# Loading the experts' table in the first band's beats, and shifting the experts, the turning back and the second normalisation by some beats

## The chip, the cores and the metric

The kernel runs on one core of a Trainium2 chip. The metric is the device time of one execution in microseconds (us), the median of several runs; less is better.

## The reference

A metaformer block on x of shape (4, 56, 56, 128) in float32. First a normalisation over the channels, an involution (a 7x7 convolution whose kernel is generated at each pixel, one for each of 16 groups of 8 channels) and a residual; then a second normalisation, a mixture of 8 experts of which each token uses its two likeliest, and a residual.

```python
def conv(x):                                  # on the normalised x
    r = relu(batch_norm(x @ w_reduce))        # 128 -> 32 channels
    kgen = (r @ w_span + b_span).reshape(B, H, W, G, 49)
    patches = ...                             # 7x7 neighbourhood of each pixel
    return einsum('bhwgk,bhwkgc->bhwgc', kgen, patches).reshape(B, H, W, C)

def ffn(t):                                   # on the normalised tokens
    probs = softmax(t @ gate_w + gate_b)
    top2_vals, top2_idx = top_k(probs, 2)     # weight 0 for the other experts
    return sum(w_e * (gelu(t @ W1[e] + b1[e]) @ W2[e] + b2[e]) for e in range(8))

x = x + conv(layer_norm(x))
out = x + ffn(layer_norm(x))
```

## The kernel before

The image is cut into 7 bands (NC) of 8 rows. Every engine has a program of its own that runs through the same numbered beats, 64 to a band (BEATS), and does at each beat what a list of beat numbers says: n is the band and o the beat in it, Q the channel group of 32 channels (four to a band, 16 beats each) and j the beat in that group. The order of work on each engine is thus written by hand; across engines only semaphores hold it. There are two bands' worth of beats more than bands, since a band's experts run one band later and its results come back two bands later.

The convolution of a band: for each group and each strip of two rows (t counts the strips), TensorE (PE) multiplies the neighbourhoods `win` by the generated kernels `kb` (apply, L1171, at j = 0, 2, 4, 6), VectorE (DVE) takes the result out of PSUM as `conv` (take_conv, L814) before the next apply may start (there is one bank for it), PE transposes it back (turn_back, L1181, at j = 3, 5, 7, 9), and DVE adds it to the rows `t_row` (add_back, L825, j = 6, 10). At odd beats PE generates the kernels of the next group (L1137), and ScalarE (ACT) copies them to `kb` (L651).

The neighbourhoods come through a padded copy `xpad` in DRAM. Rows are loaded four at a time (a unit u, two units to a band): load_x (L350) brings them to `xs`, DVE takes their moments (moments1, L770 to L785), GpSimd (POOL) makes the inverse root (rstd1, L536), ACT normalises (apply1), put_xn (L363) writes them to `xpad` in 28 small strided DMAs, and load_window (L380) reads a strip's neighbourhoods, 112 x 1792 floats, for one half of the channels into one of five buffers.

At a band's end DVE takes the moments of the finished rows (moments2), POOL the inverse root (rstd2, L547 and L549), ACT normalises to `tn` (apply2, L666), PE transposes it (turn_tn, L1194) and computes the gate (L1202). Then DVE finds the two best experts of each token and counts tokens by expert (`cum`, L907), PE adds the counts over the partitions (rank, L1212 and L1213), and DVE works out each token's place in the list sorted by expert.

POOL then writes the tokens to their places in `xrows` in DRAM with 32 indirect DMAs (scatter, L558, beats SCATTER of the next band). The sorted list has 35 tiles (NT) of 128 rows. From beat START of the next band on, at nine beats of each 16 (VISITS), a visit handles one tile: PE transposes (L1230), multiplies by W1 (L1239) and W2 (L1249); DVE copies the tile's expert from `table` to `staged` (L965) and takes the result (`yo`, L974); SP stores it to `yrows`. POOL fetches the results with 32 indirect DMAs (gather, L572, beats GATHER of the band after), DVE adds each, weighted, to `t_row` (mix, L986), and SP stores the output.

SyncE (SP) issues nearly all the other DMAs, in the order of its program; an issue whose semaphore is not there yet holds all behind it. Ahead of its beats it loads the constants, the first units, the experts' weights into `table` (L456 to L463) and writes zeros to the two `xrows` (zero_rows, L429), which padding rows of the sorted list need.

Of the kernel before, what the change touches and what calls it, by code (L numbers as in the profile page):

```python
# [14 lines left out]
def metaformer_kernel(nc, x, w_reduce, gamma, beta, mean, var, w_span, b_span,  # L15
                      gate_w, gate_b, W1, b1, W2, b2, out):
    B, H, W, C = x.shape
# [50 lines left out]
    def pair_turned(n, i):  # L68

        if i == SLOTS - 1:  # L70
            return (n + 1, 0) if n + 1 < NC else None
        return (n, i // 2 + 1) if i % 2 == 0 and i // 2 + 1 < PAIRS else None

# [12 lines left out]
    with ctx:  # L86
# [253 lines left out]
        def _(sp):  # L340
# [89 lines left out]

            load_x(0)
# [23 lines left out]
            tab = table[:, :].rearrange("p (e k) -> p e k", e=E)  # L455
            sp.dma_start(tab[:, :, 0:HID], W1.rearrange("e d h -> d e h")).then_inc(expert_loaded, 16)  # L456
            for f in range(2):
                sp.dma_start(tab[:, :, HID + f * C:HID + (f + 1) * C],
                             W2[:, f * 128:(f + 1) * 128, :].rearrange("e p c -> p e c")).then_inc(expert_loaded, 16)
            sp.dma_start(tab[:, :, 2 * HID + 2:ROW], b2.partition_broadcast(128)).then_inc(expert_loaded, 16)  # L460
            with nc.allow_non_contiguous_dma(reason="2048 bias values, once"):
                for f in range(2):
                    sp.dma_start(tab[:, :, 2 * HID + f],  # L463
                                 b1[:, f * 128:(f + 1) * 128].rearrange("e p -> p e")).then_inc(expert_loaded, 16)
            zero_rows()

            for beat in range(BEATS * (NC + 2)):
                n, o = divmod(beat, BEATS)
                if n < NC:
# [27 lines left out]
                if o == 62 and 0 <= n - 2 < NC:  # L497
                    store_out(n - 2)
                if o == 63 and n + 1 < NC:
                    load_t(n + 1)  # L500
# [4 lines left out]
        def _(pool):  # L505
# [76 lines left out]
            for beat in range(BEATS * (NC + 2)):  # L582
# [19 lines left out]
        def _(act):  # L602
# [127 lines left out]
            for beat in range(BEATS * (NC + 2)):  # L730
# [9 lines left out]
                if live:  # L740
# [7 lines left out]
                    if o in (35, 37, 39, 41) and 2 * n + 4 < UNITS:  # L748
                        apply1(2 * n + 4, o - 35, o - 33)
                    if o in (59, 61):  # L750
                        take_tnT(n, (o - 59) // 2)
                    if o in (57, 58):
                        apply2(n, o - 57)
                    if o in (61, 62):
                        apply2(n, o - 59)
                    if o == 63:
                        take_tnT(n, 2)
                if 0 <= n - 1 < NC:
                    if o == 1:
                        take_tnT(n - 1, 3)  # L760
                    if o == 3:
# [4 lines left out]
        def _(dve):  # L766
# [275 lines left out]
            for beat in range(BEATS * (NC + 3)):  # L1042
# [9 lines left out]
                if live and j in (6, 10):  # L1052
                    add_back(Q, (j - 6) // 4)
# [4 lines left out]
                if live:  # L1058
# [5 lines left out]
                    if o in (50, 51) and 2 * n + 5 < UNITS:  # L1064
                        moments1(2 * n + 5, (o - 50,))
                    if o in (54, 55):
                        moments2(2 * n, (o - 54,))
                    if o in (58, 59):
                        moments2(2 * n + 1, (o - 58,))
                    if o == 63:  # L1070
                        logits(2 * n)
                if 0 <= n - 1 < NC:
                    if o == 2:
                        logits(2 * n - 1)
                        soft_max(n - 1)
                    if o == 4:
# [274 lines left out]
```

## Time and profile before

| what | value |
|---|---|
| three runs | 1500.9, 1506.64, 1513.45 us; median 1506.64 |
| profiled execution | 1503.03 us, of which span 1501.3 |
| PE busy | 969.7 us (65%) |
| DVE, ACT, POOL busy | 494.5 (33%), 553.6 (37%), 488.4 (33%) |
| mean granted clock of PE | 0.749 of full |
| DMA | 144.02 MB, 96 GB/s over the span |

No engine is busy all the time; PE is the busiest. Shares over the whole span mix stages with different limits, so the rows below are read stage by stage: one middle band, band 0, one band's end and the tail.

### The profile page before, as it was taken

The numbers are of one execution on the slowest core, as the hardware profiler recorded it, in microseconds if no ns is written. First come the engines' busy times: TensorE is split into PE (matmuls) and PEld (weight loads), VectorE is DVE, ScalarE is ACT, GpSimd is POOL, SyncE is SP. The second block draws the span as 40 slices with busy tenths as digits, with TensorE's granted clock in tenths as the row PEclk, the third lists the DMA queues.
The fourth block names the chain that finished last, engine by engine and source line by source line (L and its number), as shares of the span: only waits on it lengthen the run. The fifth ranks groups of instructions, "written<-read, shape, count | busy, mean of one in ns | idle before, by whom it ended". The sixth has DMA issues, their size and how long they took to land.

```text
span 1501.3 us, 29680 instructions
## 1 busy us (share of the span) xinstructions
PE 969.7 (65%) x11249; PEld 845.3 (56%) x11249; DVE 494.5 (33%) x1612; ACT 553.6 (37%) x1198; POOL 488.4 (33%) x536
## 2 busy tenths in 40 slices
PE   2674781889377784686955869648786486644550
PEld 1563671778266683575844758547675485633440
DVE  6011330354033442333422334312353133522432
ACT  4341440566144262442622526314362141511230
POOL 3000126010713316234252252431424325174425
PEclk9575765898588786786876977768897687766685
DMA  5676521553252543425424264232452212222222
GB/s 137 131 230 129 116 49 41 127 134 71 79 131 61 128 102 81 120 74 132 105 78 110 76 144 105 72 90 76 103 127 75 74 49 59 72 61 76 79 76 61
DMA packets 184077, 144.02 MB, mean 96 GB/s; under 512 B 65110, under 2 KB 169558, under 8 KB 183488
## 3 DMA queue, kind: packets, MB, share of 16 engines
q1 hardware_dynamic: 168114, 115.03, 31.9%
q0 software_dynamic: 14336, 25.72, 6.0%
q8 instruction: 90, 1.47, 0.4%
q10 hardware_dynamic: 1486, 1.38, 0.4%
q14 instruction: 51, 0.42, 0.1%
HBM read 89.70 MB, written 52.36 MB: 95 GB/s over the span
## 4 chain that ended last, share of the span: by engine, by line
PE 42%; issue 22%; another core or an unknown queue 12%; SPq 6%; DVE 6%; ACT 4%; POOL 3%; DVEq 2%; DMA 2%; ACTq 1%; POOLq 0%
PE e L1171 11%; PE kg L1137 9%; PE hy L1249 6%; PE hy L1239 6%; SPq L363 3%; PE back L1181 2%; POOL got L572 2%; PE hy L1230 2%; PE misc L1202 2%; ACT kb L651 2%; DVEq L964 2%; PE misc L1194 1%; DVE staged L965 1%; ACT tn L666 1%
## 5 line engine op out<-in xcount | busy, mean ns | idle before, releaser
L1171 PE MATMUL e<-kb,win 112*32 112x64 f32 x6272 | 242.4, 290 | 255.8 <-issue 144.7
L651 ACT ACTIVATE kb<-kg 112x896 f32<-112x896 f32 x224 | 205.6, 918 | 488.5 <-remote 259.2
L1171 PEld LDWEIGHTS e<-kb,win 112*32 112x32 f32 x6272 | 182.3, 130 | 306.5 <-issue 207.4
L1137 PE MATMUL kg<-rT,wk 98*112 98x112 f32 x1792 | 280.1, 318 | 67.1 <-issue 31.9
L572 POOL DMA_INDIRECT got<-yrows,pos x224 | 214.1, 956 | 332.2 <-DVE t_row L986 115.4
L558 POOL DMA_INDIRECT xrows<-tn,pos x224 | 214.2, 956 | 302.6 <-DVE pos L944 170.4
L1137 PEld LDWEIGHTS kg<-rT,wk 98*112 98x112 f32 x1792 | 243.1, 212 | 93.6 <-issue 48.3
L701 ACT ACTIVATE hT<-hy,staged 128x128 f32<-128x128 f32 x490 | 152.5, 365 | 322.8 <-PE hy L1239 191.4
L1249 PE MATMUL hy<-staged,hT 128*128 128x128 f32 x980 | 182.5, 314 | 52.7 <-issue 21.7
L814 DVE TENSOR_TENSOR conv<-e,group_mask 128x448 f32<-128x448 f32 x112 | 69.7, 623 | 428.7 <-remote 266.5
L1239 PE MATMUL hy<-xT,staged 128*128 128x128 f32 x980 | 185.7, 317 | 20.1 <-issue 17.7
L1249 PEld LDWEIGHTS hy<-staged,hT 128*128 128x128 f32 x980 | 155.4, 224 | 62.3 <-issue 45.8
L965 DVE COPY staged<-table 128x642 f32 x245 | 122.6, 500 | 189.3 <-DVE yo L974 141.6
L1239 PEld LDWEIGHTS hy<-xT,staged 128*128 128x128 f32 x980 | 157.3, 226 | 34.4 <-issue 30.1
L974 DVE TENSOR_TENSOR yo<-hy,staged 128x128 f32<-128x128 f32 x245 | 70.2, 287 | 245.0 <-PE hy L1249 148.8
L536 POOL TENSOR_TENSOR rs<-ve,minus_half 112x8 f32<-112x8 f32 x14 | 23.1, 1649 | 230.3 <-DVE ve L785 229.9
L986 DVE SCALAR_TENSOR_TENSOR t_row<-got,wt,t_row 112x128 f32<-112x128 f32 x224 | 74.1, 349 | 39.9 <-DMA got<-yrows,pos 33.0
L1181 PE MATMUL back<-ident,conv 128*112 128x128 f32 x448 | 76.8, 297 | 2.1 <-issue 2.0
L1230 PE MATMUL hy<-ident,xin 128*128 128x128 f32 x245 | 58.7, 324 | 22.8 <-issue 16.4
L547 POOL TENSOR_TENSOR rs<-ve,minus_half 112x8 f32<-112x8 f32 x14 | 24.8, 1773 | 136.0 <-issue 84.8
L1181 PEld LDWEIGHTS back<-ident,conv 128*112 128x112 f32 x448 | 51.9, 146 | 2.7 <-issue 2.7
L693 ACT ACTIVATE xT<-hy 128x256 f32<-128x256 f32 x126 | 48.1, 381 | 8.8 <-PE hy L1230 8.8
(113 smaller groups left out, 614.2 us busy)
## 6 DMA issues: line engine op xcount, KB each, us to landing
win<-xpad SPq DMA_DIRECT2D x56, 784.0 KB
xin<-xrows SPq DMA_DIRECT2D x56, 256.0 KB
yrows<-yo SPq DMA_DIRECT2D x56, 256.0 KB
t_row<-in_x_dram SPq DMA_DIRECT2D x64, 112.0 KB
xpad<-xs SPq DMA_DIRECT2D x240, 28.0 KB
out_dram<-t_row SPq DMA_DIRECT2D x56, 112.0 KB
xs<-in_x_dram SPq DMA_DIRECT2D x48, 112.0 KB
xrows<-tn SPq DMA_DIRECT2D x4, 896.0 KB, 7.4
```

The lines of the kernel that those rows point to most:

```text
L558: pool.indirect_dma_start(xrows[n % 2], bass.IndirectOffsetOnAxis(ap=pos[n % 2][:, i:i + 1], axis=0), tn[:, c * C:(c + 1) * C], None) \
L572: pool.indirect_dma_start(got[:, slot * C:(slot + 1) * C], None, yrows[n % 2], bass.IndirectOffsetOnAxis(ap=pos[n % 2][:, k * COLS + c:k * ...
L651: act.activation(kb[:, lo:lo + 8 * PATCHES].rearrange("p (h k) -> p h k", h=2), kg[0:WIN, :].rearrange("p (h k) -> p h k", h=2)[:, :, 0:4 ...
L701: ins = act.activation(hT_at(n, i)[:, f * 128:(f + 1) * 128], h_at(i)[:, f * 128:(f + 1) * 128], ACT.Gelu, bias=staged_at(n, i)[:, 2 * HID ...
L965: dve.tensor_copy(staged_at(n, i)[:, :], table[:, bass.ds(at, ROW)]).then_inc(weights_in, 1)
L986: dve.scalar_tensor_tensor(out=to, in0=got[:, (i % 8) * C:(i % 8 + 1) * C], scalar=wt[n % 2][:, k * COLS + c:k * COLS + c + 1], in1=to, op ...
L1137: mm = pe.matmul(kg_bank[j % 2][0:WIN, i * PATCHES:(i + 1) * PATCHES], wk[:, at:at + WIN], r[:, :, :, b4 + i], start=True, stop=True, skip ...
L1171: mm = pe.matmul(to, w[:, at:at + 32], rhs, start=True, stop=True, skip_group_check=True)
L1181: mm = pe.matmul(back[0:T, s * 128:(s + 1) * 128], conv[t % 2][:, x_ * T:(x_ + 1) * T], ident[:, :], is_transpose=True, start=(x_ == 0), s ...
L1230: mm = pe.transpose(turned_at(i)[:, h * 128:(h + 1) * 128], xin[k % 2][:, at:at + C], ident[:, :])
L1239: mm = pe.matmul(h_at(i)[:, f * 128:(f + 1) * 128], staged_at(n, i)[:, f * 128:(f + 1) * 128], xT_at(i // 2)[:, at:at + 128], start=True, ...
L1249: mm = pe.matmul(y_at(i), hT_at(n, i)[:, f * 128:(f + 1) * 128], staged_at(n, i)[:, HID + f * C:HID + (f + 1) * C], start=(f == 0), stop=( ...
```

## The change

It moves instructions and adds none. (1) The table's load (now load_experts) and zero_rows no longer stand ahead of SP's beats but in band 0, at beats 26, 30, 34, 38 and 27. (2) START goes from 36 to 40, GATHER from (39, 58) to (43, 62), SCATTER from (11, 32) to (10, 32); mix keeps its distance of three beats behind the gather, over the band's edge now (MIX_LAG). (3) turn_back moves from j = 3, 5, 7, 9 to j = 2, 4, 6, 8, ahead of the apply of that beat, and add_back from j = 6, 10 to 4, 8 (12, 14 in a band's first group); the second normalisation, gate and routing follow, one to four beats earlier. (4) Of the first normalisation, load_x of a band's odd unit goes from beat 42 to 39, its moments from 50, 51 to 45, 46, its rstd1 from 61 to 48; put_xn of the even unit goes from 43 to 45; store_out and load_t go three and four beats later, into the next band.

```diff
-    START = 36
+    START = 40
-    SCATTER = (11, 32)
-    GATHER = (39, 58)
+    SCATTER = (10, 32)
+    GATHER = (43, 62)
...
+            def load_experts(part_):
+
+                tab = table[:, :].rearrange("p (e k) -> p e k", e=E)
+                if part_ == 0:
+                    sp.dma_start(tab[:, :, 0:HID], W1.rearrange("e d h -> d e h")).then_inc(expert_loaded, 16)
...
-            zero_rows()
-
-            for beat in range(BEATS * (NC + 2)):
+
+            for beat in range(BEATS * (NC + 2) + 3):
...
-                    if o == 43 and 2 * n + 4 < UNITS:
+                    if n == 0 and o in (26, 30, 34, 38):
+                        load_experts((o - 26) // 4)
+                    if n == 0 and o == 27:
+                        zero_rows()
+                    if o == 45 and 2 * n + 4 < UNITS:
                         put_xn(2 * n + 4)
-                    if o == 42 and 2 * n + 5 < UNITS:
+                    if o == 39 and 2 * n + 5 < UNITS:
                         load_x(2 * n + 5)
...
-                    if o == 55:
+                    if o == 48 and 2 * n + 5 < UNITS:
+                        rstd1(2 * n + 5)
+                    if o == 53:
                         rstd2(2 * n)
-                    if o == 59:
+                    if o == 57:
                         rstd2(2 * n + 1)
-                    if o == 61 and 2 * n + 5 < UNITS:
-                        rstd1(2 * n + 5)
...
             def add_back(Q, hf):
                 n, q = divmod(Q, QUADS)
-                dve.wait_ge(back_done, 4 * Q + 2 * hf + 2)
+                dve.wait_ge(back_done, 4 * Q + (2 * hf + 2 if q else 4))
...
-                if live and j in (6, 10):
-                    add_back(Q, (j - 6) // 4)
+                if live and j in ((12, 14) if o < 16 else (4, 8)):
+                    add_back(Q, int(j in (8, 14)))
...
             def turn_back(t):
                 Q, s = divmod(t, STRIPS)
                 pe.wait_ge(conv_ready, t + 1)
-                if s % 2 == 0 and t >= 2:
-                    pe.wait_ge(t_added, 2 * Q + s // 2)
+                if s == 0 and Q:
+                    pe.wait_ge(t_added, 2 * Q)
+                if s == 2 and Q % QUADS:
+                    pe.wait_ge(t_added, 2 * Q + 1)
...
                 if live:
+                    if j in (2, 4, 6, 8):
+                        turn_back(4 * Q + j // 2 - 1)
                     if j < 8 and j % 2 == 0:
                         apply_wait(4 * Q + j // 2)
...
-                    if j in (3, 5, 7, 9):
-                        turn_back(4 * Q + (j - 3) // 2)
...
-                    if o == 8:
+                    if o == 6:
                         rank(n - 1)
```

Line numbers of the kernel after are higher by 2 on SP, 11 on POOL, ACT and DVE and 11 to 13 on PE. The instructions of SP in band 0, before, from the end of the first writes to `xpad` on (`win<-xpad` is a window, `xs<-in_x_dram` a load_x; 28 writes to `xpad` stand where rows are left out):

```order
L456 DMA table<-in_L_ffn_W_dram 128x8x256
...
L429 DMA xrows<-tn 112x2048 x2
L429 DMA xrows<-tn 112x1024
L429 DMA xrows<-tn 112x2048 x2
L429 DMA xrows<-tn 112x1024
L380 DMA win<-xpad 112x1x1792
...
L380 DMA win<-xpad 112x1x1792 x2
L350 DMA xs<-in_x_dram 56x4x128 x4
L380 DMA win<-xpad 112x1x1792 x2
L350 DMA xs<-in_x_dram 56x4x128 x4
```

And after, from the same place (L382 is the window, L352 load_x, L437 to L446 the table, L431 the zeros):

```order
L382 DMA win<-xpad 112x1x1792
...
L382 DMA win<-xpad 112x1x1792 x2
L352 DMA xs<-in_x_dram 56x4x128 x4
L382 DMA win<-xpad 112x1x1792 x2
L437 DMA table<-in_L_ffn_W_dram 128x8x256
L431 DMA xrows<-tn 112x2048 x2
...
L431 DMA xrows<-tn 112x1024
L440 DMA table<-in_L_ffn_W_dram 128x8x128 x2
L443 DMA table<-in_L_ffn_b_dram 128x8x128
L446 DMA table<-in_L_ffn_b_dram 128x8x1 x2
L352 DMA xs<-in_x_dram 56x4x128 x4
```

The first window now stands ahead of table and zeros, and these stand between the fourth window after it and the second load_x.

On POOL in the middle of band 2, before, with the 32 gathers (`got<-yrows,pos`) around the two second normalisations (L547 and L549):

```order
L572 DMA got<-yrows,pos 112x128 x29
L547 TENSOR_TENSOR rs<-ve,minus_half 112x8
L549 TENSOR_TENSOR nb<-nm,rs 112x8
L572 DMA got<-yrows,pos 112x128 x3
L547 TENSOR_TENSOR rs<-ve,minus_half 112x8
L549 TENSOR_TENSOR nb<-nm,rs 112x8
L536 TENSOR_TENSOR rs<-ve,minus_half 112x8
L538 TENSOR_TENSOR nb<-nm,rs 112x8
L558 DMA xrows<-tn,pos 4480x128 x32
```

After, with the gathers on L583, the first normalisation on L547 and L549 and the second on L558 and L560:

```order
L583 DMA got<-yrows,pos 112x128 x11
L547 TENSOR_TENSOR rs<-ve,minus_half 112x8
L549 TENSOR_TENSOR nb<-nm,rs 112x8
L583 DMA got<-yrows,pos 112x128 x8
L558 TENSOR_TENSOR rs<-ve,minus_half 112x8
L560 TENSOR_TENSOR nb<-nm,rs 112x8
L583 DMA got<-yrows,pos 112x128 x7
L558 TENSOR_TENSOR rs<-ve,minus_half 112x8
L560 TENSOR_TENSOR nb<-nm,rs 112x8
L583 DMA got<-yrows,pos 112x128 x6
L569 DMA xrows<-tn,pos 4480x128 x32
```

Nineteen gathers stand ahead of the first of the two second normalisations and seven between them, where 29 and three stood; the odd unit's first normalisation has moved in among the gathers.

On PE around the rank of a band (`misc<-cum,before`), before:

```order
L1249 MATMUL hy<-staged,hT 128x128 x2
L1137 MATMUL kg<-rT,wk 112x112 x8
L1181 MATMUL back<-ident,conv 112x128 x4
L1230 MATMUL hy<-ident,xin 128x128 x2
L1239 MATMUL hy<-xT,staged 128x128 x2
L1249 MATMUL hy<-staged,hT 128x128 x2
L1212 MATMUL misc<-cum,before 112x8
L1213 MATMUL misc<-cum,ones 112x8
L1137 MATMUL kg<-rT,wk 112x112 x8
L1181 MATMUL back<-ident,conv 112x128 x4
```

After, with rank on L1225 and L1226, kernels on L1148, turn_back on L1194, apply on L1182 and a visit on L1243 to L1262:

```order
L1262 MATMUL hy<-staged,hT 128x128 x2
L1148 MATMUL kg<-rT,wk 112x112 x8
L1194 MATMUL back<-ident,conv 112x128 x4
L1182 MATMUL e<-kb,win 32x8x8 x28
L1252 MATMUL hy<-xT,staged 128x128 x2
L1262 MATMUL hy<-staged,hT 128x128 x2
L1225 MATMUL misc<-cum,before 112x8
L1226 MATMUL misc<-cum,ones 112x8
L1148 MATMUL kg<-rT,wk 112x112 x8
L1194 MATMUL back<-ident,conv 112x128 x4
```

Rank stood behind a turn_back and a visit; now it stands behind a turn_back, an apply and a visit.

## Rows read from the trace of the kernel before

**Rows 1.** Busy time by stretch, one middle band: busy us (instructions) of PE, PEld, DVE, ACT, POOL; clock, DMA share, GB/s.

```profile
520.00:712.00 192.00, 134.01 (x1608) 118.46 (x1607) 68.16 (x224) 78.19 (x172) 69.23 (x72) 0.77 0.41 100
```

**Rows 2.** POOL in order of time, the scatters of one band: start, us, instruction.

```profile
569.96 1.03 POOL L558 DMA_INDIRECT xrows<-tn,pos  x1 [35.24 <-DVE pos L944]
...
609.14 0.94 POOL L558 DMA_INDIRECT xrows<-tn,pos  x1 [0.30 <-issue]
```

**Rows 3.** ScalarE in order of time, its first copy after those scatters; idle time before in brackets.

```profile
615.28 0.92 ACT L651 ACTIVATE kb<-kg 112x896 f32<-112x896 f32 x1 [41.52 <-remote]
```

**Rows 4.** PE in order of time, conv steps of band 0.

```profile
114.25 1.78 PE L1171 MATMUL e<-kb,win 112*32 112x64 f32 x56 [6.01 <-issue]
...
138.75 1.77 PE L1171 MATMUL e<-kb,win 112*32 112x64 f32 x56 [19.59 <-DVE conv L814]
...
165.47 1.84 PE L1171 MATMUL e<-kb,win 112*32 112x64 f32 x56
```

**Rows 5.** DVE in order of time, first normalisation of load_x(4) and the conv behind it.

```profile
135.51 1.64 DVE L770 BATCH_NORM_STATS2 st<-xs 112x6 f32<-112x128 f32 x8 [32.97 <-DMA xs<-in_x_dram]
...
137.99 0.62 DVE L814 TENSOR_TENSOR conv<-e,group_mask 128x448 f32<-128x448 f32 x1
```

**Rows 6.** The chain of work that ended last, in band 0: start, us, what.

```profile
125.33 10.15 DMA xs<-in_x_dram
```

**Rows 7.** SP's DMA issues in order of time, band 0: start, us, line, what.

```profile
82.80 0.41 SPq L456 DMA_DIRECT2D table<-in_L_ffn_W_dram  x1
...
92.83 10.13 SPq L429 DMA_DIRECT2D xrows<-tn  x6
...
103.15 1.72 SPq L380 DMA_DIRECT2D win<-xpad  x1
...
104.91 16.64 SPq L363 DMA_DIRECT2D xpad<-t_row  x28
...
121.73 1.78 SPq L380 DMA_DIRECT2D win<-xpad  x2
...
123.63 2.12 SPq L350 DMA_DIRECT2D xs<-in_x_dram  x4
...
155.65 12.23 SPq L363 DMA_DIRECT2D xpad<-xs  x28
```

**Rows 8.** Busy time by stretch: with the table, with zeros, with windows and rows, with gathers.

```profile
83.00:95.00 12.00, 10.91 (x205) 9.91 (x203) 2.46 (x4) 4.26 (x6) 0.00 (x0) 0.63 0.93 234
...
95.00:107.00 12.00, 9.41 (x116) 7.73 (x115) 2.11 (x5) 6.93 (x9) 0.00 (x0) 0.94 1.00 342
...
122.00:145.00 23.00, 6.25 (x125) 5.58 (x126) 4.28 (x18) 1.80 (x3) 1.84 (x2) 0.50 0.84 181
...
669.00:683.00 14.00, 5.12 (x50) 4.55 (x54) 5.24 (x16) 4.36 (x10) 10.53 (x11) 0.85 0.42 95
```

**Rows 9.** PE in order of time, the waits at one band's end.

```profile
718.56 0.60 PE L1194 MATMUL misc<-ident,tn 112*128 112x112 f32 x4 [1.61 <-ACT tn L666]
...
721.67 1.74 PE L1137 MATMUL kg<-rT,wk 98*112 98x112 f32 x8 [1.46 <-ACT kb L651]
...
754.86 0.36 PE L1212 MATMUL misc<-cum,before 112*112 112x8 f32 x2 [2.04 <-DVE cum L907]
```

**Rows 10.** POOL in order of time, gathers and second normalisation at that band's end.

```profile
704.84 0.93 POOL L572 DMA_INDIRECT got<-yrows,pos  x1 [0.30 <-issue]
...
714.68 1.72 POOL L547 TENSOR_TENSOR rs<-ve,minus_half 112x8 f32<-112x8 f32 x1 [8.91 <-DVE ve L785]
...
718.52 1.15 POOL L572 DMA_INDIRECT got<-yrows,pos  x1 [0.31 <-issue]
```

**Rows 11.** Busy time by stretch, the same band end.

```profile
712.00:724.00 12.00, 8.93 (x67) 8.47 (x65) 9.39 (x46) 8.63 (x20) 6.74 (x6) 0.78 0.20 58
```

**Rows 12.** PE in order of time, two undisturbed pairs of visits in the tail.

```profile
1430.83 0.44 PE L1230 MATMUL hy<-ident,xin 128*128 128x128 f32 x2 [0.27 <-DVE yo L974]
...
1433.74 0.44 PE L1230 MATMUL hy<-ident,xin 128*128 128x128 f32 x2 [0.27 <-DVE yo L974]
```

More of the change, by code:

```diff
@@ L429, in zero_rows @@
                         sp.dma_start(rows[:, lo * C:hi * C], zeros[:, 0:(hi - lo) * C]).then_inc(rows_zero, 16)
+            def load_experts(part_):
+                tab = table[:, :].rearrange("p (e k) -> p e k", e=E)
+                if part_ == 0:
+                    sp.dma_start(tab[:, :, 0:HID], W1.rearrange("e d h -> d e h")).then_inc(expert_loaded, 16)
+                elif part_ <= 2:
+                    f = part_ - 1
+                    sp.dma_start(tab[:, :, HID + f * C:HID + (f + 1) * C],
+                                 W2[:, f * 128:(f + 1) * 128, :].rearrange("e p c -> p e c")).then_inc(expert_loaded, 16)
+                else:
+                    sp.dma_start(tab[:, :, 2 * HID + 2:ROW], b2.partition_broadcast(128)).then_inc(expert_loaded, 16)
+                    with nc.allow_non_contiguous_dma(reason="2048 bias values, once"):
+                        for f in range(2):
+                            sp.dma_start(tab[:, :, 2 * HID + f],
+                                         b1[:, f * 128:(f + 1) * 128].rearrange("e p -> p e")).then_inc(expert_loaded, 16)
             load_x(0)
@@ L496, in _ @@
                         store_rows(m, GROUPS - 1)
[L497 to L500, printed above, removed]
+                if o == 2 and 0 <= n - 3 < NC:
+                    store_out(n - 3)
+                if o == 3 and 0 < n < NC:
+                    load_t(n)
             for i in range(3):
@@ L747, in _ @@
                         apply1(2 * n + 3, o - 1, o + 1)
[L748 to L756, printed above, removed]
+                    if o in (37, 39, 41, 43) and 2 * n + 4 < UNITS:
+                        apply1(2 * n + 4, o - 37, o - 35)
+                    if o in (57, 59):
+                        take_tnT(n, (o - 57) // 2)
+                    if o in (55, 56):
+                        apply2(n, o - 55)
+                    if o in (60, 61):
+                        apply2(n, o - 58)
+                    if o == 62:
                         take_tnT(n, 2)
                 if 0 <= n - 1 < NC:
-                    if o == 1:
+                    if o == 0:
                         take_tnT(n - 1, 3)
-                    if o == 3:
+                    if o == 2:
                         exps(n - 1)
@@ L1063, in _ @@
                         moments1(2 * n + 4, (o - 26,))
[L1064 to L1070, printed above, removed]
+                    if o in (45, 46) and 2 * n + 5 < UNITS:
+                        moments1(2 * n + 5, (o - 45,))
+                    if o in (52, 53):
+                        moments2(2 * n, (o - 52,))
+                    if o in (56, 57):
+                        moments2(2 * n + 1, (o - 56,))
+                    if o == 62:
                         logits(2 * n)
                 if 0 <= n - 1 < NC:
[L1073 removed]
+                    if o == 1:
                         logits(2 * n - 1)
                         soft_max(n - 1)
+                    if o == 3:
+                        top_two(n - 1)
+                        top_first(n - 1)
                     if o == 4:
[L1077 removed]
+                        top_second(n - 1)
                     if o == 5:
[L1079 to L1082 removed]
                         second_chosen(n - 1)
                         ranks(n - 1)
+                    if o == 8:
+                        places(n - 1)
                     if o == 9:
[L1086 removed]
+                        positions(n - 1)
                     if o == 10:
[L1088 to L1089 removed]
                         experts_of_tiles(n - 1)
[L1091 to L1093 removed]
+                m, at = divmod(beat - MIX_LAG, BEATS)
+                if 0 <= m - 2 < NC:
+                    for i in rows_moved(at, GATHER):
+                        mix(m - 2, i)
         @block.tensor
```

32 lines of the change are left out of this document (6 added, 26 removed).

## Prediction

> **What bounds the kernel now.** I read first the busy time by stretch, then the queues in order of time, then the chain of waits. A band in the middle takes 192 us, in which TensorE (PE) is busy 134 [rows 1]. Its idle time is not spread out: 32 scatters follow one another on GpSimd (POOL) from 569.96 to 610.08, one each 1.24 us [rows 2], and in that stretch ScalarE's copy of kernels waits 41.52 us for something that no engine of the trace explains [rows 3]. The gathers come in shorter runs and act alike: in the run from 669 to 683 PE worked 5.12 of 14 us [rows 8]. The change issues as many of both, so this largest loss stays. What it can reach is a hole in band 0, the short waits at each band's end, and the tail.
>
> The hole: PE stops before the conv step at 114.25, and again for 19.59 us before the one at 138.75, which waits for DVE's `conv` [rows 4]. DVE had stood 32.97 us in the first normalisation, since the rows `xs` were not there [rows 5]. These landed at 125.33 + 10.15 = 135.48 [rows 6], because SP reached their issue only at 123.63: ahead of it stand 20.35 us of issuing table and zeros (82.80 to 103.15) and 28 strided writes to xpad (16.64 us) [rows 7].
>
> **Part 1: table and zeros later.** SP reaches the window of 103.15 at 82.80, 20.35 us sooner. The 28 writes behind it, 0.59 us apiece, then issue with no zeros in the queue; the same 28 took 12.23 later, 0.44 apiece [rows 7], so 4.4 us more go. The next windows are issued at 121.73 - 20.35 - 4.4 = 97.0, and the rows `xs` of load_x(4) land 135.48 - 121.73 = 13.75 later, at 110.7, not 135.5. From landing to the conv step PE needs 138.75 - 135.48 = 3.3, so that step begins at 114.0 in place of 138.75: **-24.8 us**, the 6.01 before 114.25 in it.
>
> But load_x(5) now stands behind the whole load, and DVE's request for it has moved from beat 50 to 45, ahead of the conv of the next channel group. What is in the queue from 97.0 on, by the shapes in the order: four windows and load_x(4), 3.7 MB; table, 2.6 MB; zeros, 4.6 MB; load_x(5), 0.46 MB. Windows and rows moved at 181 GB/s, a stretch with the table at 234, one with zeros at 342 [rows 8]. So 20.4 + 11.1 + 13.4 + 2.5 = 47.4 us, landing at 144.4. The normalisation takes 137.99 - 135.51 = 2.5 [rows 5], conv 0.6 and its hand-over 0.2, so the next-but-one conv step of PE starts at 147.7. Without that wait it would start at 165.47 - 24.8 = 140.7 [rows 4]. So 7.0 are given back, and the start gains **-17.8 us**. Bounds: everything at 342 GB/s takes 33 us, landing is at 130 and nothing is given back (-24.8); everything at 181 takes 63, landing is at 160, the step starts at 163.1 and the gain is -2.4. I take the middle since each class of transfer has its own row.
>
> Here the trace first: the window issued at 103.15, behind the zeros, let PE go only at 114.25 [rows 4, 7], 11 us later. The Trainium skill, "DMA: Bandwidth & Descriptors", section "Queues, rings and completion order", says that on each DMA engine the descriptors of one issuing queue are consumed in ring order. By that, load_x(5) waits for the whole load although SP issues it early; if transfers could overtake, it would land soon after its issue and the start would gain -24.8. The 11 us agree with the rule.
>
> **Part 2: the band's end.** Three waits stand on PE there: 1.61 for the normalised rows `tn`, 1.46 for the kernels `kb`, 2.04 for the counts `cum` [rows 9], 5.1 a band. The rank's wait shrinks to 0.3: it is still asked for one beat after DVE's counts, but where PE had a turn_back and a visit in between it now has a turn_back, a conv step (1.78 [rows 4]) and a visit (-1.75). The wait for `tn` halves (-0.8), since the second normalisation begins two beats sooner and its transposition too, so that the distance between them stays and only the visits between are other ones. The wait for `kb` stays. What is late next is DVE's conv: at beats 52 and 56 the second normalisation (some 2.5 us of DVE, as in [rows 5]) now precedes the conv and add that PE turns back; I give back 0.75 for that. Net -1.75 - 0.8 + 0.75 = -1.8; six band ends have a next band behind them: **-11 us**. Bounds: 0 (each wait comes back elsewhere) and -5.1 x 6 = -31.
>
> Turning back before the conv step instead of after it I cost at nothing: both that turn and the conv step wait for the same conv of DVE, as at 138.75 [rows 4], so the wait moves from one to the other. add_back at j = 4 and 8 stands on DVE ahead of a conv whose matmuls come behind that turn anyway; it adds a small operation where DVE is late, no wait of its own. load_t and store_out, three to four beats later, are asked for first at j = 12 of the band's first group, nine beats behind: nothing.
>
> **Part 3: scatters and gathers.** Their number is the same, and their length is POOL's 1.24 us apiece. The runs change from 8, 11, single ones, 7 and 3 to 8 or more, 8, 7 and 6 with the two second normalisations between. A freeze costs by the length of the run less some 2 us at its start, so about the same: **0**, bounds -5 and +3 a band; the first scatter comes a beat sooner, as does all before it.
>
> Against the shift speaks a second rule. The row: a gather among the normalisations takes 1.15 us, elsewhere 0.93 [rows 10], and DVE is busy 9.39 of 12 us there [rows 11]. The Trainium skill, "SBUF — State Buffer", section "SBUF: two separate sides", says that while DVE runs a copy in its two-port mode GpSimd is locked out and cannot write the descriptors of its DMAs. By the rows 13 gathers a band lose 0.2 each, 2.6 us of POOL, which is not the bound; it enters the rival below.
>
> **Part 4: the tail.** Experts begin four beats later, so three more visits are left when the last band's conv is over. Two undisturbed visits take 1433.74 - 1430.83 = 2.91 [rows 12]: 3 x 1.45 = +4.4. These visits leave the conv phase, where they shared PE, and all ends about two beats' work of normalisation sooner: -2.4. Net **+2**, bounds 0 and +4.4.
>
> **Sum.** -17.8 - 11 + 0 + 2 = -26.8 against the profiled execution's own 1503.03 (its span is 1501.3): 1476.2. The three runs have a median of 1506.64, 3.6 above; from there it is 1479.8, and I say **1480**. A change of less than 1%, 15 us, cannot be told from none here, so faster begins under 1491.6 and slower above 1521.7.
>
> **Rivals.** *The hole only moves.* load_x(5) lands near its late bound (gain -2.4 to -8), and the band-end waits come back at DVE's conv (0): with +2 this gives 1499 to 1507, no change. For it: the load is 7.2 MB and the DMA share was 0.93 while the table moved [rows 8]; DVE's request has moved five beats ahead. Against it: the zeros by themselves ran at 342.
>
> *Gathers hold back the second normalisation* (slower). Thirteen to fifteen gathers now stand in POOL's queue ahead of rstd2 of either half, and a run of seven, 7 x 1.24 = 8.7 us, stands between the two. Before, POOL had been idle 8.91 us when the first normalisation came [rows 10]. If the run's freeze falls on that chain and PE waits for `tn` all of the 8.7 in five bands, that is +43.5; with -17.8 + 2 the time is 1506.6 + 27.7 = 1534. It outweighs the rest from 15.8 / 5 = 3.2 us a band, and is measurably slower from (15.8 + 15) / 5 = 6.2. Lock-outs would add up to 13 x 0.2 x 5 = 13 us of POOL, which decides nothing alone. Against it: in the trace of before 29 gathers are through 8.9 us ahead of that normalisation, and beats move in step.
>
> *All three band-end waits go,* and load_x(5) lands early: -24.8 - 31 + 2 gives 1453. For it: PE is kept full outside the freezes, so work moved into a wait is not paid twice. Against it: `kb` is not touched.
>
> **How the numbers follow.** Forecast 0.55 (1465 to 1495), hole only moves 0.22, gathers in the way 0.14, all waits gone 0.09. Predicted is the forecast's 1480. The range goes from 1456, which takes the better part of the last case, to 1512, which takes in all of no change; the gathers' case and the extreme of the other are left out, some 2 in 10. Faster by over 1%: the forecast less its upper edge, 0.50, and the last case, 0.09: 0.59. Slower: the gathers' case above 6.2 us a band, 0.11. Within 1%: 0.30.
>
> **What would show it.** In the changed kernel's profile PE's waits for the conv in band 0 should be two, near 114 (short) and about 7 us near 141 to 148; SP's windows of the next channel half stand at 83 and 97, table and zeros after 105; load_x(5) lands at 140 to 149. PE's wait for `cum` falls to 0.3 a band, that for `tn` to 0.8. The bands still take some 190 us each, the scatters still 40 us. I am wrong if load_x(5) lands after 155, if the second normalisation on POOL waits for gathers, or if the runs of gathers freeze PE for longer than before.

## The result and the profile after

The changed kernel takes 1455.91 us (median of 10 runs, 1443.08 to 1458.1), the one before 1506.67 in the same comparison: a ratio of 0.9647, 95% interval 0.9616 to 0.9677, or 53 us less. The prediction was 1480, with a range from 1456 to 1512: the way was right, the gain about twice what was forecast, and the time lies just under the range. The profiled execution of after took 1454.66, its span is 1452.9.

Where the time went is seen from the kernels' copies of ScalarE, which stand at the same beats in both programs. The first copy in bands 1, 2 and 6, and the last copy of all, in the kernel before:

```profile
196.44 0.92 ACT L651 ACTIVATE kb<-kg 112x896 f32<-112x896 f32 x1 [4.04 <-PE kg L1137]
...
351.60 0.92 ACT L651 ACTIVATE kb<-kg 112x896 f32<-112x896 f32 x1 [4.32 <-PE kg L1137]
...
1114.99 0.92 ACT L651 ACTIVATE kb<-kg 112x896 f32<-112x896 f32 x1 [3.38 <-PE kg L1137]
...
1240.87 0.92 ACT L651 ACTIVATE kb<-kg 112x896 f32<-112x896 f32 x1 [0.65 <-PE kg L1137]
```

And in the kernel after:

```profile
180.24 0.92 ACT L662 ACTIVATE kb<-kg 112x896 f32<-112x896 f32 x1 [0.86 <-PE kg L1148]
...
329.49 0.92 ACT L662 ACTIVATE kb<-kg 112x896 f32<-112x896 f32 x1 [0.24 <-PE kg L1148]
...
1074.79 0.92 ACT L662 ACTIVATE kb<-kg 112x896 f32<-112x896 f32 x1 [0.24 <-PE kg L1148]
...
1195.21 0.92 ACT L662 ACTIVATE kb<-kg 112x896 f32<-112x896 f32 x1 [5.79 <-remote]
```

The differences of these rows, in the profiled executions: the start (up to band 1) 16.2 us less, band 1 5.9 less, bands 2 to 5 together 18.1 less (745.3 against 763.4), band 6 5.5 less, and from the last copy to the end 2.7 less (257.7 against 260.4). They add up to the 48.4 between the spans.

The start, on SP (start, us, line and what; windows on L382, load_x on L352, the zeros on L431, W2 on L440):

```profile
81.98 0.82 SPq L382 DMA_DIRECT2D win<-xpad  x1
82.85 12.98 SPq L365 DMA_DIRECT2D xpad<-t_row  x28
96.00 2.44 SPq L382 DMA_DIRECT2D win<-xpad  x2
98.57 2.08 SPq L352 DMA_DIRECT2D xs<-in_x_dram  x4
...
103.19 17.16 SPq L431 DMA_DIRECT2D xrows<-tn  x6
120.38 9.98 SPq L440 DMA_DIRECT2D table<-in_L_ffn_W_dram  x2
...
137.48 2.86 SPq L352 DMA_DIRECT2D xs<-in_x_dram  x4
```

The two first normalisations on DVE that wait for these loads, and the conv steps of PE behind each:

```profile
110.34 1.64 DVE L781 BATCH_NORM_STATS2 st<-xs 112x6 f32<-112x128 f32 x8 [7.79 <-DMA xs<-in_x_dram]
...
142.74 1.65 DVE L781 BATCH_NORM_STATS2 st<-xs 112x6 f32<-112x128 f32 x8 [10.43 <-DMA xs<-in_x_dram]
```

```profile
115.18 1.76 PE L1182 MATMUL e<-kb,win 112*32 112x64 f32 x56
...
146.93 1.83 PE L1182 MATMUL e<-kb,win 112*32 112x64 f32 x56
```

The step that began at 138.75 [rows 4] begins at 115.18, the one of 165.47 at 146.93, 18.5 us sooner. The second load is issued at 137.48 and its rows let DVE go at 142.74, after a wait of 10.43.

One middle band by stretch, with the columns of [rows 1]:

```profile
513.00:700.00 187.00, 133.11 (x1606) 116.86 (x1605) 69.04 (x222) 78.29 (x172) 69.30 (x72) 0.77 0.43 104
```

PE is as busy as before (133.11 of 187 us, not 134.01 of 192); idle time has gone. At the end of band 1, which has no gathers, PE's transposition of `tn` begins without a wait and then after 1.91:

```profile
316.88 0.57 PE L1207 MATMUL misc<-ident,tn 112*128 112x112 f32 x4
...
322.94 0.57 PE L1207 MATMUL misc<-ident,tn 112*128 112x112 f32 x4 [1.91 <-ACT tn L677]
```

At the end of band 3, which has them, PE waits 0.43 before the first transposition, where [rows 9] had 1.61, but 3.80 and 3.48 before the second and the third, which had no wait; the rank waits 0.20, not 2.04:

```profile
678.48 0.98 PE L1207 MATMUL misc<-ident,tn 112*128 112x112 f32 x4 [3.80 <-remote]
...
689.74 0.98 PE L1207 MATMUL misc<-ident,tn 112*128 112x112 f32 x4 [3.48 <-issue]
...
716.25 0.36 PE L1225 MATMUL misc<-cum,before 112*112 112x8 f32 x2 [0.20 <-DVE cum L918]
```

These two waits are not for `tn`. The rows of the second transposition were normalised at 670.44 + 1.65 = 672.09, those of the third by 682.53; the waits end 1.7 and 3.1 us behind the runs of seven and six gathers shown next, and the trace names no engine for them. The second half's `ve` was ready at 673.88:

```profile
670.44 1.65 ACT L677 ACTIVATE tn<-t_row,nb,rs 112x128 f32<-112x128 f32 x4
...
673.71 0.17 DVE L796 TENSOR_TENSOR ve<-vi,sq 112x8 f32<-112x8 f32 x1
```

On POOL, the gathers of that band: a run of eight from 625.80, runs of three, four and four, then seven between the two second normalisations and six behind them. Shown are ends of runs:

```profile
625.80 1.03 POOL L583 DMA_INDIRECT got<-yrows,pos  x1 [18.42 <-DMA yrows<-yo]
...
634.65 0.93 POOL L583 DMA_INDIRECT got<-yrows,pos  x1 [0.30 <-issue]
640.25 1.00 POOL L583 DMA_INDIRECT got<-yrows,pos  x1 [4.67 <-DVE t_row L997]
...
668.07 1.12 POOL L583 DMA_INDIRECT got<-yrows,pos  x1 [0.50 <-POOL nb L560]
...
675.88 0.95 POOL L583 DMA_INDIRECT got<-yrows,pos  x1 [0.30 <-issue]
676.86 1.68 POOL L558 TENSOR_TENSOR rs<-ve,minus_half 112x8 f32<-112x8 f32 x1
...
679.34 1.08 POOL L583 DMA_INDIRECT got<-yrows,pos  x1 [0.28 <-POOL nb L560]
...
685.69 0.93 POOL L583 DMA_INDIRECT got<-yrows,pos  x1 [0.30 <-issue]
```

### The profile page after: what moved, and what is told of

The parts are those of the page before. It is cut to its first block, busy times and chain, and to the rows that moved or that the text cites. A ratio compares the mean times of both kernels' runs of the same rounds, so it can differ in the third digit from the quotient of the medians.

```text
span 1452.9 us, 29676 instructions
## 1 busy us (share of the span) xinstructions
PE 965.9 (66%) x11249; PEld 838.8 (58%) x11249; DVE 497.1 (34%) x1612; ACT 554.9 (38%) x1198; POOL 487.4 (34%) x536
## 4 chain that ended last, share of the span: by engine, by line
PE 42%; issue 21%; another core or an unknown queue 9%; SPq 7%; DVE 7%; ACT 6%; POOL 3%; DVEq 2%; DMA 1%; ACTq 1%; POOLq 0%
PE e L1182 12%; PE kg L1148 9%; PE hy L1252 6%; PE hy L1262 5%; SPq L365 3%; PE back L1194 3%; POOL got L583 2%; DVEq L975 2%; ACT kb L662 2%; PE misc L1215 2%; PE hy L1243 2%; ACT tn L677 1%; DVE staged L976 1%; PE misc L1207 1%
## 5 line engine op out<-in xcount | busy, mean ns | idle before, releaser
L1182 PE MATMUL e<-kb,win 112*32 112x64 f32 x6272 | 244.3, 291 | 195.8 <-issue 184.6
L1182 PEld LDWEIGHTS e<-kb,win 112*32 112x32 f32 x6272 | 185.3, 131 | 247.1 <-issue 233.6
L583 POOL DMA_INDIRECT got<-yrows,pos x224 | 215.3, 961 | 327.9 <-DMA yrows<-yo 140.3
L1148 PE MATMUL kg<-rT,wk 98*112 98x112 f32 x1792 | 271.1, 315 | 57.3 <-ACT kb L662 45.0
L1148 PEld LDWEIGHTS kg<-rT,wk 98*112 98x112 f32 x1792 | 234.3, 207 | 84.6 <-ACT kb L662 56.7
L1262 PE MATMUL hy<-staged,hT 128*128 128x128 f32 x980 | 180.0, 313 | 48.3 <-issue 26.6
L1262 PEld LDWEIGHTS hy<-staged,hT 128*128 128x128 f32 x980 | 155.0, 225 | 54.4 <-issue 30.9
L547 POOL TENSOR_TENSOR rs<-ve,minus_half 112x8 f32<-112x8 f32 x14 | 23.2, 1658 | 276.5 <-DVE ve L796 272.3
L1194 PE MATMUL back<-ident,conv 128*112 128x128 f32 x448 | 77.9, 302 | 22.5 <-DVE conv L825 22.3
L1194 PEld LDWEIGHTS back<-ident,conv 128*112 128x112 f32 x448 | 54.8, 149 | 28.1 <-DVE conv L825 25.3
L1243 PE MATMUL hy<-ident,xin 128*128 128x128 f32 x245 | 57.8, 320 | 19.6 <-issue 10.1
L704 ACT ACTIVATE xT<-hy 128x256 f32<-128x256 f32 x126 | 48.0, 381 | 10.8 <-PE hy L1243 10.8
L1207 PE MATMUL misc<-ident,tn 112*128 112x112 f32 x112 | 22.1, 336 | 42.5 <-remote 21.5
```

Of the source, the lines that this page charges most:

```text
L583: pool.indirect_dma_start(got[:, slot * C:(slot + 1) * C], None, yrows[n % 2], bass.IndirectOffsetOnAxis(ap=pos[n % 2][:, k * COLS + c:k * ...
L1148: mm = pe.matmul(kg_bank[j % 2][0:WIN, i * PATCHES:(i + 1) * PATCHES], wk[:, at:at + WIN], r[:, :, :, b4 + i], start=True, stop=True, skip ...
L1182: mm = pe.matmul(to, w[:, at:at + 32], rhs, start=True, stop=True, skip_group_check=True)
L1194: mm = pe.matmul(back[0:T, s * 128:(s + 1) * 128], conv[t % 2][:, x_ * T:(x_ + 1) * T], ident[:, :], is_transpose=True, start=(x_ == 0), s ...
L1243: mm = pe.transpose(turned_at(i)[:, h * 128:(h + 1) * 128], xin[k % 2][:, at:at + C], ident[:, :])
L1262: mm = pe.matmul(y_at(i), hT_at(n, i)[:, f * 128:(f + 1) * 128], staged_at(n, i)[:, HID + f * C:HID + (f + 1) * C], start=(f == 0), stop=( ...
```

## The experiments

Times are medians of four or five executions and are set against the kernel before in the same comparison, since the chips differ by up to 1%; "of after" means the difference from 0.9647 times 1506.67.

**Undoing one part, or making one alone.** load_back puts the loop over load_experts and zero_rows ahead of the beats again. load_only is the kernel before with table and zeros moved from ahead of the beats to these:

```diff
+                    if n == 0 and o in (26, 30, 34, 38):
+                        load_experts((o - 26) // 4)
+                    if n == 0 and o == 27:
+                        zero_rows()
```

> The changed kernel with the table and the zeros issued ahead of the beats again, all else as changed. The prediction's part 1 (17.8 us at the start, band 0 of after is 17.8 us earlier at its last beat): 1456 + 18 = 1474. If the later beats of the change had filled the hole by themselves, it stays below 1462.

> The kernel before with the load alone moved to the beats of band 0. Part 1 as predicted: 1506.7 - 17.8 = 1489; in this kernel the second load of rows is asked for five beats later, so up to 24.8 may be kept: 1482. If the gain of the whole change comes from the load by keeping all later bands in step, 1456 to 1465.

load_back: 1464.34, ratio 0.9735 (0.9708 to 0.9762), 13 us of after lost. load_only: 1485.13, ratio 0.9880 (0.9853 to 0.9908), 18 us gained. In load_back's trace band 1's first copy stands at 197.5, 17.2 later than in after, so the start is worth what was expected; in load_only it stands at 174.0, 22.5 earlier than before, as DVE asks for the second load five beats later there.

experts_back sets START, SCATTER and GATHER back, turning_back the beats and places of turning back, second normalisation, gate and routing, and SCATTER too (only part of its edit is shown):

```diff
-    START = 40
+    START = 36
-    SCATTER = (10, 32)
+    SCATTER = (11, 32)
-    GATHER = (43, 62)
+    GATHER = (39, 58)
```

```diff
-                    if j in (2, 4, 6, 8):
-                        turn_back(4 * Q + j // 2 - 1)
...
+                    if j in (3, 5, 7, 9):
+                        turn_back(4 * Q + (j - 3) // 2)
```

> The changed kernel with START, SCATTER and GATHER of before, so that the gathers stand in the band where they stood. Theory: the gathers' runs, cut to 8, 3, 4, 4, 7 and 6 by the shift, hold the other engines for less, 23 us over bands 2 to 5; then 1456 + 20 to 25 = 1476 to 1481. Rival (the prediction's part 3 and 4: gathers 0, tail +2): 1452 to 1456, and the gain sits in the band's end.

> The changed kernel with turning back, second normalisation, gate and routing at the beats of before. Rival (the gain sits in the band's end, all waits gone): 1456 + 31 = 1487; the prediction's part 2: 1456 + 11 = 1467. Theory (the gain sits in the gathers' runs): band 1, which has no gathers, got 3 to 6 us shorter, the ends of the others got longer, so 1456 to 1464.

experts_back: 1484.35, ratio 0.9860 (0.9839 to 0.9881): 32 us of after lost. turning_back: 1462.41, ratio 0.9723 (0.9701 to 0.9744): 11 us lost, what the prediction gave that part. The three parts give 13 + 32 + 11 = 56 of the 53: within their intervals they add, and the largest is the one that the prediction set at +2. SCATTER is put back in two of them, and the moves of the first normalisation, part (4) of the change, in none, so neither has a value of its own here. The traces do not place all of it: of the 33.2 us by which experts_back's span is longer, 10.8 are in band 1, which has no gathers, 9.5 in bands 2 to 5 and 11.0 in band 6. In turning_back's, an execution of 1451.51 where its other four took 1460.37 to 1464.91, band 1 takes 5.4 more than in after, but bands 2 to 5 only 732.0.

**Experts or gathers?** experts36_gathers43 has only START back at 36; gathers_late has GATHER = (48, 63); start44 has START = 44 and GATHER = (47, 64).

> The changed kernel with START 36 of before and GATHER (43, 62) of after, so that only the experts stand where they stood. If the gain of the second part is the place of the gathers: 1453 to 1462. Rival, it is the place of the experts (their stores behind the 28 writes to xpad): 1476 to 1486 as with both moved back.

> The changed kernel with GATHER (48, 63): the first run of gathers falls on the beats with conv steps (48 to 54) instead of on those without (43 to 47). Theory: while POOL issues, PE gets few instructions, and a conv step is 56 of them, so a run costs most where conv steps stand: 5 to 8 us a band more in five bands, 1481 to 1496. Rival (what counts is the length of the runs, which get no longer): 1450 to 1462.

> The changed kernel with the experts four beats later still: START 44, GATHER (47, 64). Theory (a run of gathers starts when the last expert's rows are stored, four beats later for four beats of START, and costs 4 us more where it meets conv steps, here those of beats 48 to 54): two to four us a band more in five bands and 4 us in the tail: 1470 to 1480. Rival (later is better since the stores of the experts come clear of the writes to xpad): 1440 to 1456.

experts36_gathers43: 1474.58, ratio 0.9823 (0.9755 to 0.9891), 26 us of after lost (11 either way). The numbers of GATHER do not say when gathers run. POOL's first gather waits for the store of the last expert's rows, and so for START. In experts36_gathers43 the run of eight goes off as soon as these rows are there, for its beat is long past on POOL:

```profile
626.95 1.03 POOL L583 DMA_INDIRECT got<-yrows,pos  x1 [10.07 <-DMA yrows<-yo]
...
635.71 0.93 POOL L583 DMA_INDIRECT got<-yrows,pos  x1 [0.31 <-issue]
654.83 1.00 POOL L583 DMA_INDIRECT got<-yrows,pos  x1 [18.18 <-DVE t_row L997]
```

It falls between two copies of ScalarE that stand 12.3 us apart:

```profile
628.47 0.93 ACT L662 ACTIVATE kb<-kg 112x896 f32<-112x896 f32 x1
...
640.77 0.92 ACT L662 ACTIVATE kb<-kg 112x896 f32<-112x896 f32 x1 [0.86 <-PE kg L1148]
```

The same two beats in the kernel before (12.1 apart):

```profile
649.66 0.93 ACT L651 ACTIVATE kb<-kg 112x896 f32<-112x896 f32 x1
...
661.72 0.93 ACT L651 ACTIVATE kb<-kg 112x896 f32<-112x896 f32 x1
```

In after the run stands three copies later, and the two copies that enclose it are 7.3 apart:

```profile
630.00 0.92 ACT L662 ACTIVATE kb<-kg 112x896 f32<-112x896 f32 x1
...
637.33 0.92 ACT L662 ACTIVATE kb<-kg 112x896 f32<-112x896 f32 x1 [4.86 <-remote]
```

Band 1, without gathers, has 4.4 and 4.1 between the former two beats in these traces, and 2.3 between the latter in after's. So the first run costs some 8 us where it stood and 5 where it stands now. The runs behind it differ too: 8, 3, 8, 7 and 6 in this band of experts36_gathers43, 8, 3, 4, 4, 7 and 6 in after. gathers_late: 1463.13, ratio 0.9726 (0.9675 to 0.9776), 12 lost. start44: 1474.83, ratio 0.9800 (0.9749 to 0.9852), 23 lost, as expected, but not where it was expected: in its trace bands 2 to 5 take 750.7 in all against 745.3, and the stretch behind the last copy 274.6 against 257.7. Whether conv steps make a run dear is not settled: gathers_late takes 741.0 in its bands 2 to 5, but it also cut the run of eight, into 3 and 5 in most bands, and start44 into 4 and 4. What START 36 costs is shown by the run; why a run costs more there than four beats later is open. The tail took 253.0 with START 36 in experts36_gathers43 but 259.5 in experts_back, 257.7 in after, and 274.6 with START 44: the prediction's +4.4 for four beats is not shown.

**What the others wait for while POOL issues.** gathers_direct takes the gathers away from POOL and gives them to SP as plain DMAs; it leaves out the addressing by token, so each reads 112 rows in order:

```diff
-                    for i in rows_moved(o, GATHER):
-                        gather(n - 2, i)
...
+                sp.dma_start(got[:, slot * C:(slot + 1) * C], yrows[n % 2][T * i:T * (i + 1), :]) \
+                    .then_inc(got_row[slot], 16)
```

> The changed kernel, with the 32 gathers of a band replaced by 32 plain DMAs of the same size that SP issues at the same beats, under the same waits; it leaves out the addressing by token, so that wrong rows are added. If POOL's issuing of indirect DMAs is what holds the others: 20 to 27 us a band less in bands 2 to 5 and some in band 6, 1325 to 1360. Rival (the bytes, the adding on DVE or the waits cost that): 1440 to 1460.

1328.13, ratio 0.8836 (0.8788 to 0.8883), 122 us below after: bands 2 to 5 take 677.9, not 745.3, and the tail 200.9, not 257.7. With the same bytes and the same additions, it is the gathers as indirect DMAs of POOL that hold the others; this run does not part the issuing from the order in which rows are read, the spaced kernels below do, for the scatters.

gathers_paced, scatters_paced, both_paced and scatters_paced_wide let POOL wait for ScalarE's copy before the gathers or scatters of each even beat (the wide one spreads them over (10, 39)):

```diff
+                    if n < NC and o % 2 == 0 and rows_moved(o, SCATTER):
+                        pool.wait_ge(kb_act, 8 * (beat // 16 + 1) + o % 16 // 2)
                     for i in rows_moved(o, SCATTER):
                         scatter(n - 1, i)
```

> The changed kernel; at even beats POOL waits for ScalarE's copy of the odd beat before, so that gathers come in runs of three to four, with PE's beats between. Theory (a run of POOL's indirect DMAs holds the others for its length less some 4 us): runs of 3 to 4 cost nearly nothing, 4 to 10 us a band less in five bands: 1405 to 1436. Rival (each gather holds them for its own 1.24 us, however spread): 1453 to 1460.

> The changed kernel; POOL waits in the same way among the scatters, so that they come three to two beats and not 32 in a row. Theory: most of the 39 us a band comes back in bands 1 to 6, less what PE then has to do in them: 25 us in six bands, 1306, between 1240 and 1400. Rival (each scatter holds the others for its own 1.24 us): no change, 1450 to 1465.

> Both of these waits. Theory: the two gains add, 1260 to 1380. Rival: 1450 to 1470.

> The paced scatters over beats 10 to 38 instead of 10 to 31, two to three between two pauses. If a run costs its length less some 2 us: eight pauses more than one, 2 us each over six bands, some 20 us below the first paced one: 1365 to 1385. Rival (the pauses give back nothing more, and the experts wait for the last scatter): 1390 to 1420.

gathers_paced: 1465.72, ratio 0.9686 (0.9619 to 0.9753), no gain. Its gathers still came in runs of 2, 7, 2, 4, 4, 7 and 6, since the copies were mostly done already, so it says nothing on the length of runs. scatters_paced: 1396.7, ratio 0.9214 (0.9137 to 0.9290). both_paced: 1392.21, ratio 0.9188 (0.9128 to 0.9247). scatters_paced_wide: 1380.0, ratio 0.9181 (0.9131 to 0.9232). The pauses give back 65 to 70 us, not the 150 of the theory. In scatters_paced's trace the scatters of band 3 still came in runs of 12, 3, 3, 3, 6 and 5, and the run of 12 held ScalarE's copies 17.0 us apart; what a run of three costs is not shown. Each against its own kernel before, the wide one is only some 5 us under scatters_paced, within the intervals, and not the 20 expected.

The last six put one other instruction of POOL behind each scatter (in some also behind each gather), so that no two indirect DMAs are neighbours; k is the number of columns of a power, 0.58 us for one, 0.74 for two, 1.21 for five:

```diff
+            def pause(k):
+                if pauses[0]:
+                    pool.wait_ge(gap_done, pauses[0])
+                nc.gpsimd.tensor_tensor(gap[:, 0:k], ones[:, 0:k], minus_half[0:T, 0:k], ALU.pow).then_inc(gap_done, 1)
+                pauses[0] += 1
...
                         scatter(n - 1, i)
+                        if n < NC:
+                            pause(5)
```

> The changed kernel with a power of five columns on POOL, some 1.1 us, behind each scatter, so that no two scatters follow each other at once. Theory (a run costs its length less about 1 us, by the two paced kernels): 32 runs of one cost some 10 us a band where 39 stood: 1290 to 1360. Rival (the others are held for a share of the time in which POOL issues, wherever the pauses are): as the paced one over beats 10 to 38, 1375 to 1395, or more as the experts wait for the last scatter.

> The same, and a power of two columns, some 0.5 us, behind each gather. Theory: the gathers' 25 us a band fall by a third or more: 1250 to 1330. Rival: the gathers cost the same, and the second normalisation behind them comes later: no less than scatters_spaced, up to 30 us more.

scatters_spaced: 1435.57, ratio 0.9554 (0.9503 to 0.9604). both_spaced: 1428.16, ratio 0.9505 (0.9456 to 0.9555). The first lies above both of its ranges, the second 7 us under the first; the rival's last words on the first, that the experts wait for the last scatter, are what the trace shows. ScalarE's copies of one band, at beat 15 (the next followed 3.7 us later, not 41 to 44 as in bands 2 to 5 of before and after), and at beats 37 and 39:

```profile
536.49 0.92 ACT L673 ACTIVATE kb<-kg 112x896 f32<-112x896 f32 x1
...
578.23 0.92 ACT L673 ACTIVATE kb<-kg 112x896 f32<-112x896 f32 x1 [0.60 <-PE kg L1159]
...
617.84 0.92 ACT L673 ACTIVATE kb<-kg 112x896 f32<-112x896 f32 x1 [0.86 <-PE kg L1159]
```

There PE waits for the first sorted rows, which cannot be read before the last scatter:

```profile
614.97 0.69 PE L1254 MATMUL hy<-ident,xin 128*128 128x128 f32 x2 [33.96 <-DMA xin<-xrows]
```

The stop is gone from its place, and POOL's 32 x 2.4 us have become what the experts wait for. So the pause was shortened: two columns in scatters_half, one in scatters_short, two (scatters) and one (gathers) in both_half, and in scatters_blink a fill of one column behind each scatter, with the gathers as in both_half.

> As scatters_spaced, with a power of two columns (0.73 us) behind each scatter in place of five (1.21 us). In scatters_spaced ScalarE's copy waited 3.8 us at beat 15, not 43.8, but 39.4 at beat 37 for the last scatter. If the shorter pause also lets the others run: the last scatter is 15 us sooner, 15 us a band less in six bands, 1335 to 1355. If it is too short, the 40 us are back at beat 15: 1440 to 1460.

> The same with one column (some 0.57 us): if that is still enough, 5 us a band below scatters_half: 1300 to 1330; if not, 1440 to 1460.

> scatters_half with a pause of one column behind each gather of the bands that still convolve. The gathers' stops of PE go and the second normalisation waits less behind them than in both_spaced (7 us below scatters_spaced): 10 to 20 below scatters_half, 1315 to 1345.

> As both_half, with a fill of one column (some 0.1 us) behind each scatter instead of a power of two columns (0.73 us). If any instruction of POOL between two indirect DMAs is enough: no stop at beat 15, scatters 1.4 us apart, nothing to wait for at beat 37: 1180 to 1260. If the pause has to last, the 40 us at beat 15 are back: 1420 to 1450.

scatters_half: 1361.58, ratio 0.8990 (0.8940 to 0.9040). scatters_short: 1330.09, ratio 0.8777 (0.8728 to 0.8827). both_half: **1324.01, ratio 0.8755 (0.8702 to 0.8808), the fastest** of those that leave nothing out, 9% under after, though scatters_short's interval overlaps with it. scatters_blink: 1444.91, ratio 0.9581 (0.9562 to 0.9600). In scatters_short POOL does 0.58 us of other work between two scatters:

```profile
499.95 0.99 POOL L578 DMA_INDIRECT xrows<-tn,pos  x1 [0.19 <-issue]
500.97 0.58 POOL L569 TENSOR_TENSOR gap<-ones,minus_half 112x1 f32<-112x1 f32 x1
501.74 0.98 POOL L578 DMA_INDIRECT xrows<-tn,pos  x1 [0.18 <-issue]
```

and ScalarE's copies go on beside them:

```profile
498.15 0.92 ACT L673 ACTIVATE kb<-kg 112x896 f32<-112x896 f32 x1 [0.17 <-PE kg L1159]
...
501.48 0.92 ACT L673 ACTIVATE kb<-kg 112x896 f32<-112x896 f32 x1
```

The wait at beat 37 has become shorter but has not gone. PE still waits there for the first sorted rows, and the two copies around it are 18.7 us apart in this band:

```profile
560.02 0.69 PE L1254 MATMUL hy<-ident,xin 128*128 128x128 f32 x2 [13.07 <-DMA xin<-xrows]
```

In scatters_blink the other instruction takes 0.11 us, and 0.3 us lie between the DMAs:

```profile
536.05 0.96 POOL L583 DMA_INDIRECT xrows<-tn,pos  x1
537.02 0.11 POOL L574 MEMSET gap<- 112x1 f32 x1
537.32 0.95 POOL L583 DMA_INDIRECT xrows<-tn,pos  x1 [0.19 <-issue]
```

The stop is back, 44.0 us from one copy to the next:

```profile
535.87 0.92 ACT L680 ACTIVATE kb<-kg 112x896 f32<-112x896 f32 x1 [0.46 <-PE kg L1166]
...
579.85 0.92 ACT L680 ACTIVATE kb<-kg 112x896 f32<-112x896 f32 x1 [35.88 <-PE kg L1166]
```

An instruction in between is not enough. With a pause of 0.8 us from one DMA's end to the next one's start the stop at beat 15 is gone, with one of 0.3 it is there. The two also differ in the instruction, a power against a fill; no run parts this from the length.

## Why the prediction was wrong

- **Part 1, table and zeros: right in size, the second load by another way.** Forecast were windows at 97.0, load_x(4) at 110.7, the next step at 114.0, load_x(5) at 144.4 and -17.8; the trace has 96.00, 110.34, 115.18, 142.74 and, at the step of [rows 4], -18.5. Undone it costs 13 (6 either way), alone it brings 18 (4 either way). The second load did come behind the whole load, but otherwise than told: it was not issued early to wait in the queue, SP itself reached it only at 137.48, after 17.16 us of issuing zeros and 9.98 of W2, and it landed some 5 us later. That its landing came out within 2 us is in part luck, and the rule on ring order was not put to the test by it.
- **Part 2, the band's end: right in sum, wrong in its parts.** Forecast -11, measured 11 (6 either way) by turning_back. But it was to come from each end alike. Band 1, without gathers, took 5.9 less. In band 3 the wait before the first transposition of `tn` fell more than forecast (1.61 to 0.43), and that for `cum` as forecast (2.04 to 0.20), but 3.80 and 3.48 came up before the next two, where runs of seven and six gathers now stand. The second rival named this place, but not the way: the seven gathers do hold back the second half's inverse root, by 3.0 us (673.88 to 676.86), yet PE's two waits are not for `tn`. So the right sum is luck; where in bands 2 to 5 its 11 us lie is not shown.
- **Part 3, scatters and gathers "0, bounds -5 and +3 a band": the step that failed.** It held that a freeze costs by the length of a run and that the runs stay about as long, so that moving them costs nothing. Putting START, SCATTER and GATHER back loses 32 us (6 either way), START alone 26 (11 either way): where 0 was put, and +2 for the tail, stood some -30, at or beyond the lower bound of -5 in each of five bands. The prediction had read the numbers of GATHER as the gathers' place, while the release of the first one is a store of the experts. It also forecast runs of 8 or more, 8, 7 and 6, where the trace has 8, 3, 4, 4, 7 and 6. The first run gave some 3 us a band. Where the rest lies is open: traces of the same program differ by 8 us over bands 2 to 5 (after 745.3, load_back 737.3), and a third of experts_back's loss stands in band 1, where nothing is gathered.
- **Part 4, the tail: +2 forecast, -2.7 in the traces** (260.4 to 257.7). The +4.4 of three more visits is neither shown nor refuted, since kernels with the same START differ by more than that behind the last copy (253.0 and 259.5 with START 36).

The rival with all waits gone, at 1453, came nearest in time and was not what happened: the second and third transposition wait longer than before.

## What to carry to other kernels

A table that orders work on an engine says when it may start, not when it does: look for the semaphore of the first instruction of a run, and for what moves that. Where one engine's run stops all the others, first measure what spreading it out gives, here 9% for a pause of 0.6 us behind each of 32 DMAs, before moving it elsewhere; and when a stop is removed, look at once for who waits for the now longer run, here the experts, who wait for the last scatter.

## What the runs showed of the hardware

- Indirect DMAs that POOL issues 1.24 us apart, end to start 0.3 us, hold PE and ScalarE: up to 44 us from one copy to the next for 32 of them. With 0.8 us from end to start, ScalarE's copies follow each other by 2.0 to 6.7 us in band 3 of scatters_short, until the experts wait for the sorted rows. The trace puts PE's waits in it down to "issue", so what is held is not visible in it; that it is the supply of instructions is a guess.
- The 32 gathers of a band as plain DMAs of SP, of the same size but with the rows in order, cost 17 us less a band (745.3 to 677.9 over four bands) and 57 us less in the tail.
- The Trainium skill's "SBUF — State Buffer", section "SBUF: two separate sides", tells of DVE starving the descriptors of GpSimd's DMAs. Of that the trace of after shows little: a gather directly behind the second normalisation takes 1.12 or 1.08 us, the others of that band 0.93 to 1.12. What is large goes the other way, from POOL's DMAs to the other engines.
